# Attention layer of a graph network: two passes over halves of i, early ranks, a one-hot sort, and den on ScalarE

## The chip, the cores and the metric

The kernel runs on one core of one Trainium2 chip. The metric is the device time of one execution in microseconds (us), the median of several runs.

## The reference

```python
h = maximum(layernorm(x), 0)                       # x: 2048 x 128
XW = h @ W                                         # W: 128 x 128
s_col = XW @ a[0, :128];  s_row = XW @ a[0, 128:]
Z1 = leaky_relu(s_row[:, None] + s_col[None, :], 0.01)
den = exp(Z1)                                      # 2048 x 2048
num = adj @ den                                    # adj: 2048 x 2048
att = where(num != 0, den / num, 0)
out = x + adj @ (att @ XW)
```

All data are float32. adj has about 0.8% non-zero entries, but the kernel treats it as dense.

## The kernel before

The full product adj @ den is avoided. exp(leaky_relu(s+c)) is one product of a term of the row and a term of the column for s+c > 0, and another for s+c < 0. The 2048 columns are sorted by c (`rank`), and for a block J of 128 sorted columns each row k is below the block's sign change, above it, or among its members. Members need a matmul with their own `den` (128x128); all others are summed up in two carry rows for each block. So num for all blocks comes out of S = 32 slot steps. Each step takes up to R = 126 member rows and two carry rows of adj transposed (`adj_t_dram`, 128 rows of 8 KB), gathered by an indirect DMA into one of the RING = 4 buffers of `ring`, and multiplied by `den_now` (C = 4 matmuls of 128x512, the `slots` of TensorE, L492). VectorE adds each result into `big[:, J]` (`add`, L882), which holds num of sorted block J by all i. A step whose member list does not fill 126 slots gathers row 0 in the free ones, with a weight of zero. From step T = 16 on, one block J = s - 16 is complete in each step: ScalarE makes 1 over num squared (`inverse`: Square L631, Ln L634, Exp L636), VectorE multiplies (`scale` L890, then `att` L897, both in place over `big[:, J]`), and TensorE sums att by XW (`product`, L514), LAG = 3 steps behind. SyncE reloads adj transposed into `big[:, J]`, and the final stage (L566) multiplies it by the sums.

Ahead of the steps:

- The layernorm, XW and the scores (`table` holds XW, c, s and later w = exp of c).
- TensorE turns the 16 row tiles of adj (`turn_adj`, L335), ScalarE copies them to `big` (L581), and SyncE stores `big` to `adj_t_dram` in 16 pieces of 1 MB (L232). SyncE's queue is in order: 16 loads, 16 stores, 16 reloads.
- VectorE counts ranks (L733, L738), one tile at a time from c of all columns (`col_bc`), which TensorE spreads over the partitions (`col_scores`, L399) after the row scores (L392).
- GpSimd scatters the rows of `table` to DRAM by rank (L270, 16 indirect DMAs), and reads them back sorted (L275). w of the sorted columns is spread by TensorE through `diag` (L861, L475) into `w_bc`.
- VectorE works out which node sits in which slot (L758 to L855, one chain of small operations, each of which waits for the one before), with matmuls for the prefix sums (L441, L442) and to put the numbers in slot order (`pick_row`, L461). TensorE makes the carry rows (`carries`, L449, 32 outputs wide, four tiles t at a time beside each other), folds them (L469), and ScalarE stores them (L617).

`big`, `ring` and the `reg_` tiles fill nearly all of the on-chip memory, so tiles share places. The order on every engine is the order in which the code is written; semaphores tie them. `link` in the code waits for the operation before it.

Of the kernel before, what the change touches and what calls it, by code (L numbers as in the profile page):

```python
# [32 lines left out]
def build_gnn(nc, x, adj, w, a, out):  # L33
# [8 lines left out]
    COL_C, COL_S, COL_W, FX = FO, FO + 1, FO + 2, FO + 3  # L42
# [6 lines left out]
    LAG = 3  # L49

    EARLY = 1

# [3 lines left out]
    RANK_FROM = 11  # L56
    RING = 4
    H = N // 2

# [4 lines left out]
    with ExitStack() as ctx:  # L64
# [6 lines left out]

        adj_t_dram = nc.dram_tensor("adj_t_dram", (N + 2 * T, N), F32, kind="Internal").ap()
        adj_t_rows = adj_t_dram[0:N, :].rearrange("(t p) i -> p t i", p=P)
        adj_t_halves = adj_t_dram.rearrange("k (h i) -> (k h) i", h=2)
        table_dram = nc.dram_tensor("table_dram", (N, FX), F32, kind="Internal").ap()
# [3 lines left out]


        big = sb("big", [P, T, N])

# [5 lines left out]
        table = sb("table", [P, T, FX])  # L88

        x_sb = reg_w[:, :].rearrange("p (t f) -> p t f", f=P)  # L90
        pick_row = reg_w[:, :].rearrange("p (t r) -> p t r", r=P)
# [3 lines left out]
        diag = reg_sq[:, :].rearrange("p (t r) -> p t r", r=P)  # L95
        square = reg_sq
        col_bc = reg_n
        c_diag = reg_n[:, :].rearrange("p (t r) -> p t r", r=P)
        scaled = reg_n

# [17 lines left out]
        fold = sb("fold", [P, 2 * T])  # L118
# [3 lines left out]
        iota_tile = sb("iota_tile", [P, T])  # L122
        iota_chunk = sb("iota_chunk", [P, T])
        node = sb("node", [P, T])
        prow = sb("prow", [P, 1])
        row_flag = sb("row_flag", [P, 4])
        a_t = sb("a_t", [P, 2])
# [4 lines left out]
        smax = sb("smax", [P, 1])  # L132
# [4 lines left out]
        rank_u = sb("rank_u", [P, T], U32)  # L137
        slot_idx = sb("slot_idx", [P, S], U32)
        half_idx = sb("half_idx", [P, 2, EARLY], U32)
        slot_gp = sb("slot_gp", [P, S])  # L140
        slot_p = sb("slot_p", [P, S])
        w_inv = sb("w_inv", [P, T])
# [3 lines left out]
        den_now = sb("den_now", [P, RING, P])  # L146

        xw_now = sb("xw_now", [P, RING, FO])
        before, after, iota_row, w_rep = [xw_now[:, k, :] for k in range(4)]
# [4 lines left out]
        carry_w = temp(T, 2 * T)  # L154

# [5 lines left out]
        zeros = den_now[:, 2:4, :].rearrange("p k n -> p (k n)").bitcast(BF16)  # L161
        stats = row_bc[:, 0:6 * T].rearrange("p (t n) -> p t n", n=6)
# [6 lines left out]
        wide = ring[:, 3, 2 * TOTAL:2 * TOTAL + S * T].rearrange("p (s b) -> p s b", b=T)  # L169
        tied = den_now[:, 0, :].bitcast(BF16)  # L170
        carry_parts = ring[:, 0, :]
        carry_sb = ring[0:2 * T, 1, :]


        sum_t = ring[:, 0, :]
# [826 lines left out]
```

## Time and profile before

| what | value |
|---|---|
| median of 3 runs | 361.23 us (359.96 to 362.61) |
| the profiled execution | 360.28 us |
| its span, first to last instruction | 358.1 us |
| TensorE busy | 315.2 us (88% of the span) |
| VectorE busy | 246.5 us (69%) |
| ScalarE busy | 153.1 us (43%) |
| GpSimd busy | 70.2 us (20%) |
| bytes moved by DMA | 89.70 MB, mean 250 GB/s |

The span leaves 2.2 us of the profiled execution outside, and this execution lies 0.95 us below the median. In the profile PE is TensorE's matmuls, DVE VectorE, ACT ScalarE, POOL GpSimd, SP SyncE. A matmul of float32 data is two instructions in it, a float32 transpose and a bfloat16 matmul are one. L12 is line 12 of the kernel.

### The profile page before, as it was taken

Reading aid. Unit: us, or ns where it says so; the run is one execution under the profiler, and the core shown is the slowest. Engines: PE = TensorE matmul, PEld = TensorE weight load, DVE = VectorE, ACT = ScalarE, POOL = GpSimd, SP = SyncE. Lnnn points to the kernel's source line nnn. Section 1 sums busy time; section 2 is a strip of 40 time slices with the busy share of each in tenths; the row PEclk is TensorE's granted clock in tenths of the full one; section 3 lists DMA queues with packets and bytes.
Section 4 is the critical chain, followed back from the end, with each engine's and each line's share of the span. In section 5 each row is a group of like instructions: output and inputs, shape, how many; then the busy total and the mean of one; then the engine's idle time right before and its main releaser. Section 6 shows DMA issues by size and latency. Waiting matters only on the chain.

```text
span 358.1 us, 4128 instructions
## 1 busy us (share of the span) xinstructions
PE 315.2 (88%) x1192; PEld 155.8 (44%) x1193; DVE 246.5 (69%) x427; ACT 153.1 (43%) x188; POOL 70.2 (20%) x82
## 2 busy tenths in 40 slices
PE   7999886297806999999949999999999989999995
PEld 2787775224202444444414444344444435444442
DVE  2971799889103788889999999999999973000001
ACT  1558796001304000000298888888899860000000
POOL 2000000377116223223220221342312000000000
PEclk9999998589967999999996999999999999999999
DMA  7988899999996889888861678767743477000002
GB/s 256 422 302 328 307 369 371 397 366 351 352 328 213 356 299 318 307 288 318 313 242 48 237 304 338 294 248 304 309 193 124 178 285 234 0 2 29 0 29 59
DMA packets 17875, 89.70 MB, mean 250 GB/s; under 512 B 1698, under 2 KB 3876, under 8 KB 9764
## 3 DMA queue, kind: packets, MB, share of 16 engines
q1 hardware_dynamic: 12276, 53.55, 40.5%
q0 software_dynamic: 5536, 35.70, 27.1%
q10 hardware_dynamic: 48, 0.26, 0.2%
q8 instruction: 8, 0.13, 0.1%
q14 instruction: 7, 0.06, 0.1%
HBM read 70.35 MB, written 19.16 MB: 250 GB/s over the span
## 4 chain that ended last, share of the span: by engine, by line
PE 41%; DVE 19%; issue 12%; POOL 5%; DVEq 4%; DMA 3%; ACT 3%; ACTq 0%; POOLq 0%
PE ps L492 19%; PE ps L566 15%; POOL table_dram L270 5%; DVE big L882 5%; DVE big L897 5%; DMA table<-table_dram 3%; PE ps L514 3%; DVE reg_w L733 3%; DVEq L876 3%; DVE reg_sq L733 3%; PE ps L475 2%; DVE den_now L738 1%; DVE reg_n L890 1%; PE ps L504 1%; ACT reg_sq L634 1%
## 5 line engine op out<-in xcount | busy, mean ns | idle before, releaser
L492 PE MATMUL ps<-ring,den_now 128*128 128x512 f32 x248 | 118.3, 604 | 6.5 <-DVE big L882 6.4
L882 DVE SCALAR_TENSOR_TENSOR big<-big,goes_on,ps 128x512 f32 (+1 forms) x98 | 82.0, 882 | 6.6 <-PE ps L492 5.6
L492 PEld LDWEIGHTS ps<-ring,den_now 128*128 128x128 f32 x248 | 46.5, 192 | 70.5 <-issue 47.5
L514 PE MATMUL ps<-big,xw_now 128*128 (+1 forms) x128 | 65.2, 604 | 1.4 <-DVE big L897 1.4
L631 ACT ACTIVATE reg_sq<-big 128x1024 f32 (+1 forms) x32 | 33.6, 1049 | 71.7 <-DVE big L882 70.2
L566 PE MATMUL ps<-big,ring 128*128 128x512 f32 x128 | 55.4, 592 | 0.0
L283 POOL DMA_INDIRECT ring<-adj_t_dram,slot_idx x31 | 31.2, 1006 | 103.8 <-PE ps L492 99.0
L897 DVE TENSOR_TENSOR big<-reg_n,reg_sq 128x1024 f32<-128x1024 f32 (+1 forms) x32 | 38.9, 1216 | 2.1 <-ACT reg_sq L636 2.0
L890 DVE SCALAR_TENSOR_TENSOR reg_n<-row_bc,w_inv,big 128x1024 f32<-128x1024 f32 x32 | 39.7, 1273 | 0.1
L979 DVE TENSOR_TENSOR ring<-ps,ring 128x512 f32<-128x512 f32 x4 | 2.8, 691 | 53.7 <-PE ps L556 53.7
L514 PEld LDWEIGHTS ps<-big,xw_now 128*128 128x128 f32 x128 | 24.7, 195 | 33.8 <-issue 31.6
L634 ACT ACTIVATE reg_sq<-reg_sq,eps_col 128x1024 f32<-128x1024 f32 x32 | 36.8, 1150 | 1.1
L581 ACT COPY big<-ps 128x512 f32<-128x512 f32 x64 | 32.5, 617 | 10.1 <-PE ps L335 10.1
L566 PEld LDWEIGHTS ps<-big,ring 128*128 128x128 f32 x128 | 24.1, 190 | 29.2 <-issue 28.9
L636 ACT ACTIVATE reg_sq<-reg_sq 128x1024 f32<-128x1024 f32 x32 | 33.8, 1057 | 1.1
L335 PE MATMUL ps<-ident,ring 128*128 128x128 f32 x256 | 30.8, 274 | 2.8 <-ACT big L581 1.8
L335 PEld LDWEIGHTS ps<-ident,ring 128*128 128x128 f32 x256 | 28.1, 141 | 5.4 <-issue 3.6
L650 ACT COPY ring<-ps 128x512 f32<-128x512 f32 x4 | 2.3, 586 | 59.2 <-PE ps L566 59.2
L270 POOL DMA_INDIRECT table_dram<-table,rank_u x16 | 17.8, 1110 | 26.1 <-DVE rank_u L748 21.5
L299 POOL TENSOR_SCALAR xw_now<-table 128x128 f32<-128x128 f32 x16 | 15.7, 984 | 16.8 <-PE ps L514 16.4
L872 DVE TENSOR_SCALAR den_now<-reg_w,slot_gp,slot_p 128x128 f32 x32 | 11.0, 342 | 7.2 <-issue 7.2
L475 PE MATMUL ps<-reg_sq,ones 128*128 128x512 f32 x8 | 5.4, 837 | 11.7 <-DVE reg_sq L861 11.7
(166 smaller groups left out, 204.9 us busy)
## 6 DMA issues: line engine op xcount, KB each, us to landing
ring<-in_adj SPq DMA_DIRECT2D x16, 1024.0 KB, 7.4
adj_t_dram<-big SPq DMA_DIRECT2D x16, 1024.0 KB, 6.7
big<-adj_t_dram SPq DMA_DIRECT2D x16, 1024.0 KB, 5.1
table<-table_dram POOLq DMA_DIRECT2D x1, 1048.0 KB, 12.0
out<-ring SPq DMA_DIRECT2D x4, 256.0 KB, 2.3
ring<-adj_t_dram,slot_idx POOLq DMA_INDIRECT x31, 6.7
table_dram<-table,rank_u POOLq DMA_INDIRECT x16, 5.7
adj_t_dram<-ring ACTq DMA_DIRECT2D x1, 256.0 KB, 7.6
```

Source lines behind the costliest of these rows:

```text
L270: nc.gpsimd.indirect_dma_start(out=table_dram, out_offset=bass.IndirectOffsetOnAxis(ap=rank_u[:, t:t + 1], axis=0), in_=table[:, t, :], in ...
L335: last = nc.tensor.transpose(ps[:, C + g, k * P:(k + 1) * P], ring[:, r % RING, t * P:(t + 1) * P], ident[:])
L492: nc.tensor.matmul(ps[:, c, :], den_now[:, k, :], ring[:, k, c * CH:(c + 1) * CH], start=True, stop=True).then_inc(num_done, 1)
L514: nc.tensor.matmul(ps[:, C + c, :], xw_now[:, s, :], big[:, J, c * CH:(c + 1) * CH], start=False, stop=False, skip_group_check=True).then_ ...
L566: last = nc.tensor.matmul(ps[:, C + c, :], att_sum[:, t, :], big[:, t, c * CH:(c + 1) * CH], start=(t == 0), stop=(t == T - 1))
L581: nc.scalar.copy(big[:, g * G:(g + 1) * G, r * P:(r + 1) * P], ps[:, C + g, :].rearrange("p (k i) -> p k i", k=G)).then_inc(adj_sb, 1)
L631: nc.scalar.activation(half, big[:, J, h * H:(h + 1) * H], ACT.Square).then_inc(squared, 1)
L634: nc.scalar.activation(half, half, ACT.Ln, bias=eps_col[:, 1:2]).then_inc(logged, 1)
L636: nc.scalar.activation(half, half, ACT.Exp, scale=-1.0).then_inc(recip_ok, 1)
L882: V.scalar_tensor_tensor(out=part, in0=part, scalar=goes_on[:, bass.ds(s, 1)], in1=ps[:, c:c + n, :].rearrange("p b n -> p (b n)"), op0=AL ...
L890: V.scalar_tensor_tensor(out=scaled[:, half], in0=row_bc[:, half], scalar=w_inv[:, bass.ds(J, 1)], in1=big[:, J, half], op0=ALU.max, op1=A ...
L897: V.tensor_tensor(big[:, J, h * H:(h + 1) * H], scaled[:, h * H:(h + 1) * H], square[:, h * H:(h + 1) * H], ALU.mult).then_inc(att_ok, 1)
```

## The change

Line numbers below are those of the changed kernel.

1. **Two passes.** The S = 32 slot steps are run twice, first for the left half of i (1024 columns), then for the right: STEPS = 64 half steps, each of a gather of 4 KB rows, two matmuls (L511) and one addition of 128x1024 (L902). adj transposed lies in two DRAM tensors. The first needs only row tiles 0 to 7. The left half's eight stores go out together, the right half's first when all is turned and the rest one for every two half steps. The ring has HALF_RING = 8 half buffers.
2. **Blocks.** Each of the 32 half blocks e is scaled at half step 16 + 2e for e < 16 and 32 + e after that, its `att` comes two and its `product` three half steps later (L522). The final stage is split into the part over the first eight tiles, which is interleaved with the last products, and the rest (L542).
3. **Early ranks.** c is spread ahead of the row scores, without `c_diag` (L407), and the ranks start behind it. The largest s comes from a reduction over all partitions on GpSimd (L296) instead of VectorE's.
4. **One-hot sort.** w and the node number are put in sorted order by TensorE (L476), from one-hots of the rank's low part (L308, 16 operations of GpSimd) and high part (VectorE). XW times w is stored unsorted (L304), and each sorted block of it is gathered when it is needed (`gather_xw`, L312). The scatter, the read back and `diag` are gone.
5. **Carries** are four matmuls of 256 columns beside each other for each tile, which need no fold.
6. **den** is made by ScalarE (L640, Relu with scale and bias), six half steps ahead.
7. **Empty slots** get an index above the gather's bound.

```diff
+    COUNTS_AFTER = {7: (0, 1), 8: (2,), 9: (3, 4), 10: (5, 6), 11: (7, 8), 12: (9, 10), 13: (11, 12, 13, 14)}
+    HALF_RING = 2 * RING
+    DEN_LEAD = 6
+    STEPS = 2 * S
+    def scale_step(e):
+        return 2 * e + T if e < T else S + e
+    def att_step(e):
+        return scale_step(e) + 2
+    def product_step(e):
+        return scale_step(e) + LAG
...
+            for k in range(PIECES):
+                if k:
+                    sp.wait_ge(num_done, 2 * k * HC)
+                store_piece(1, k)
...
-            for t in range(T):
-                nc.gpsimd.indirect_dma_start(
-                    out=table_dram, out_offset=bass.IndirectOffsetOnAxis(ap=rank_u[:, t:t + 1], axis=0),
-                    in_=table[:, t, :], in_offset=None).then_inc(table_stored, 16)
-            pool.wait_ge(table_stored, 16 * T)
-            pool.dma_start(table[:], table_dram.rearrange("(t p) f -> p t f", p=P)).then_inc(table_loaded, 16)
...
+            pool.wait_ge(lo_ok, 1)
+            for t in range(T):
+                nc.gpsimd.tensor_scalar(lo_hot[:, t, :], iota_row, lo[:, t:t + 1], None,
+                                        ALU.is_equal).then_inc(lo_hot_ok, 1)
...
+                if g >= HALF_RING:
+                    pool.wait_ge(num_done, (g - HALF_RING + 1) * HC)
+                if g == HALF_RING - 1:
+                    pool.wait_ge(carry_stored[1], 64)
+                if g == S:
+                    pool.wait_ge(adj_t_stored[1], 16 * PIECES)
+                nc.gpsimd.indirect_dma_start(
+                    out=half_slots[k], out_offset=None, in_=adj_t[h],
+                    in_offset=bass.IndirectOffsetOnAxis(ap=slot_idx[:, s:s + 1], axis=0),
+                    bounds_check=N + 2 * T - 1, oob_is_err=False).then_inc(gathered[k], 16)
...
+                while atts < BLOCKS and att_step(atts) <= g:
+                    att(atts)
+                    atts += 1
+                while scales < BLOCKS and scale_step(scales) <= g:
+                    scale(scales)
+                    scales += 1
```

TensorE between the slot numbers and the first slot matmul, before: one short stretch of carries, the fold, w through `diag`.

```order
L449 MATMUL ps<-big,reg_n 32x512 x48
L461 MATMUL ps<-reg_sq,reg_w 128x96 x16
L449 MATMUL ps<-big,reg_n 32x512 x16
L469 MATMUL ps<-ring,fold 32x512 x4
L475 MATMUL ps<-reg_sq,ones 128x512 x4
L480 MATMUL ps<-den_now 128x512 x4
L504 MATMUL ps<-ring,den_now 128x512 x4
```

The same place in the changed kernel:

```order
L462 MATMUL ps<-big,reg_n 32x256 x64
L476 MATMUL ps<-reg_sq,reg_w 128x32 x16
L462 MATMUL ps<-big,reg_n 32x256 x24
L484 MATMUL ps<-reg_sq,reg_w 128x96 x16
L493 MATMUL ps<-ident,w_sorted 128x128 x16
L462 MATMUL ps<-big,reg_n 32x256 x40
L511 MATMUL ps<-ring,den_now 128x512 x40
```

The sort (L476) stands behind the left half's carries (x64), the spreading of w (L493) behind the picks, and 40 carry matmuls of the right half now stand between it and the first slot matmul.

VectorE in the late steps, before: two additions and two `att` in turns, then both `scale` of the next block, then den.

```order
L882 SCALAR_TENSOR_TENSOR big<-big,goes_on,ps 128x1024
L897 TENSOR_TENSOR big<-reg_n,reg_sq 128x1024 [waits recip_ok,scaled_ok]
L882 ISA [waits num_done]
L882 SCALAR_TENSOR_TENSOR big<-big,goes_on,ps 128x1024
L897 TENSOR_TENSOR big<-reg_n,reg_sq 128x1024 [waits recip_ok,scaled_ok]
L890 SCALAR_TENSOR_TENSOR reg_n<-row_bc,w_inv,big 128x1024 [waits num_added,att_ok] x2
```

In the changed kernel, two half steps around the 48th:

```order
L902 SCALAR_TENSOR_TENSOR big<-big,goes_on,ps 128x1024
L919 TENSOR_TENSOR big<-reg_n,reg_sq 128x1024 [waits recip_ok,scaled_ok]
L911 SCALAR_TENSOR_TENSOR reg_n<-row_bc,w_inv,big 128x1024 [waits att_ok,num_added]
L896 TENSOR_LOAD block_int
L896 ISA x2
L902 ISA [waits num_done,num_added]
L902 SCALAR_TENSOR_TENSOR big<-big,goes_on,ps 128x1024
```

den has left the queue, and an `att` stands behind the addition of its own half step, whose slot matmuls it so waits for.

TensorE from half step 19 on, in the changed kernel: one product (L522) for two half steps of slot matmuls (L511), where before a slot matmul and a product matmul took turns.

```order
L511 MATMUL ps<-ring,den_now 128x512 x40
L522 MATMUL ps<-big,table 128x512 x2
L511 MATMUL ps<-ring,den_now 128x512 x4
L522 MATMUL ps<-big,table 128x512 x2
L511 MATMUL ps<-ring,den_now 128x512 x4
```

The product comes behind the slot matmuls of half steps 18 and 19 (the 37th to the 40th), and so on behind every second half step.

## Rows read from the trace of the kernel before

**Rows 1.** The chain that ended last: shares of the span by line

```profile
PE ps L492 19%; PE ps L566 15%; POOL table_dram L270 5%; DVE big L882 5%; DVE big L897 5%; DMA table<-table_dram 3%; PE ps L514 3%; DVE reg_w L733 3%; DVEq L876 3%; DVE reg_sq L733 3%; PE ps L475 2%; DVE den_now L738 1%; DVE reg_n L890 1%; PE ps L504 1%; ACT reg_sq L634 1%
```

**Rows 2.** Windows: length, busy time by engine, TensorE clock, DMA share, GB/s

```profile
45.00:100.00 55.00, 38.45 (x374) 22.75 (x374) 43.28 (x126) 19.21 (x37) 19.27 (x18) 0.88 0.97 366
116.50:178.00 61.50, 61.34 (x143) 26.88 (x144) 53.02 (x89) 1.16 (x2) 16.06 (x18) 1.00 0.88 314
178.00:262.00 84.00, 77.83 (x171) 32.50 (x169) 83.86 (x84) 73.97 (x70) 21.27 (x20) 0.96 0.67 260
262.00:353.30 91.30, 89.68 (x227) 40.40 (x227) 35.91 (x36) 29.31 (x29) 4.36 (x3) 1.00 0.28 98
```

**Rows 3.** Timeline ahead of the steps: start, length, what, idle before

```profile
41.79 2.35 DVE L733 TENSOR_SCALAR_CACHE_REDUCE reg_w<-reg_n,c_nat 128x2048 bf16<-128x2048 f32 x1
67.27 0.17 DVE L748 CAST rank_u<-rank 128x16 uint32<-128x16 f32 x1
67.75 1.22 POOL L270 DMA_INDIRECT table_dram<-table,rank_u  x1 [21.54 <-DVE rank_u L748]
90.97 0.18 DVE L855 TENSOR_SCALAR goes_on<-goes_on 128x32 f32<-128x32 f32 x1
107.58 0.25 DVE L859 RECIPROCAL w_inv<-table 128x16 f32<-128x16 f32 x1 [16.43 <-DMA table<-table_dram]
116.48 3.67 PE L504 MATMUL ps<-ring,den_now 128*128 128x512 f32 x8 [1.67 <-issue]
```

**Rows 4.** Timeline of TensorE, ScalarE and SyncE's queue while adj is turned

```profile
18.90 3.81 PE L380 MATMUL ps<-w_aug,reg_sq 128*128 128x130 f32 x32 [0.17 <-DVE reg_sq L696]
45.72 7.86 ACT L581 COPY big<-ps 128x512 f32<-128x512 f32 x16
48.85 50.05 SPq L232 DMA_DIRECT2D adj_t_dram<-big  x16
```

**Rows 5.** Groups of instructions: count, busy us, mean ns of one

```profile
L449 PE MATMUL ps<-big,reg_n 128*32 128x512 f32 x128 | 15.1, 626 | 0.0
L335 PE MATMUL ps<-ident,ring 128*128 128x128 f32 x256 | 30.8, 274 | 2.8 <-ACT big L581 1.8 <-DMA ring<-in_adj 0.9
L461 PE MATMUL ps<-reg_sq,reg_w 128*128 128x96 f32 x32 | 3.8, 277 | 2.0 <-DVE reg_sq L830 2.0
L299 POOL TENSOR_SCALAR xw_now<-table 128x128 f32<-128x128 f32 x16 | 15.7, 984 | 16.8 <-PE ps L514 16.4
L283 POOL DMA_INDIRECT ring<-adj_t_dram,slot_idx x31 | 31.2, 1006 | 103.8 <-PE ps L492 99.0 <-PE ps L504 3.9 <-issue 0.9
L872 DVE TENSOR_SCALAR den_now<-reg_w,slot_gp,slot_p 128x128 f32 x32 | 11.0, 342 | 7.2 <-issue 7.2
```

**Rows 6.** Two stretches of the chain: start, length, what

```profile
123.74 54.33 PE ps L492 x126
297.45 27.47 PE ps L566 x64
```

**Rows 7.** Timeline of one late step, VectorE, ScalarE, GpSimd

```profile
236.30 2.47 DVE L890 SCALAR_TENSOR_TENSOR reg_n<-row_bc,w_inv,big 128x1024 f32<-128x1024 f32 x2
238.94 1.27 DVE L882 SCALAR_TENSOR_TENSOR big<-big,goes_on,ps 128x1024 f32 x1
240.14 1.21 DVE L897 TENSOR_TENSOR big<-reg_n,reg_sq 128x1024 f32 x1
239.76 1.15 ACT L634 ACTIVATE reg_sq<-reg_sq,eps_col 128x1024 f32<-128x1024 f32 x1
240.56 1.27 POOL L299 TENSOR_SCALAR xw_now<-table 128x128 f32<-128x128 f32 x1
```

**Rows 8.** Timeline around 290 us: a product, and a copy that waits for one

```profile
290.60 1.95 PE L514 MATMUL ps<-big,xw_now 128*128 128x512 f32 x4 [0.27 <-DVE big L897]
295.75 0.69 DVE L968 COPY ring<-ps 128x512 f32<-128x512 f32 x1 [0.17 <-PE ps L514]
```

**Rows 9.** DMA issues: KB each, median us from issue to landing

```profile
ring<-adj_t_dram,slot_idx POOLq DMA_INDIRECT x31, 6.7
```

More of the change, by code:

```diff
@@ L145, in build_gnn @@
         goes_on = sb("goes_on", [P, S])
-        den_now = sb("den_now", [P, RING, P])
-        xw_now = sb("xw_now", [P, RING, FO])
-        before, after, iota_row, w_rep = [xw_now[:, k, :] for k in range(4)]
+        den_now = sb("den_now", [P, HALF_RING, P])
+        before, after, iota_row, w_rep = [den_now[:, 4 + k, :] for k in range(4)]
         bound_in = temp(T)
@@ L324, in _ @@
+            pool.wait_ge(xw_stored, 16)
+            pool.wait_ge(node_sorted_ok, 1)
+            pool.wait_ge(adj_turned, T * C)
+            pool.wait_ge(slots_ok, 1)
+            pool.wait_ge(carry_stored[0], 64)
+            pool.wait_ge(adj_t_stored[0], 16 * PIECES)
+            for g in range(STEPS):
+                gather(g)
+                if g >= HALF_RING and g % 2 == 0 and g < HALF_RING + 2 * T:
+                    gather_xw((g - HALF_RING) // 2)
         @block.tensor
@@ new lines, in _, with slots @@
+                last.then_inc(w_bc_done, 1)
+            carries(1, 6, range(6, T))
+            def slots(g):
+                k, b = g % HALF_RING, g % 2 * HC
+                if g == 0:
+                    pe.wait_ge(w_bc_ok, C)
+                    pe.wait_ge(slots_ok, 1)
+                    pe.wait_ge(carry_sb_ok, 1)
+                pe.wait_ge(den_ok, g + 1)
+                pe.wait_ge(gathered[k], 16 * (g // HALF_RING + 1))
+                if g >= 2:
+                    pe.wait_ge(num_added, g - 1)
+                for c in range(HC):
+                    nc.tensor.matmul(ps[:, b + c, :], den_now[:, k, :], half_slots[k][:, c * CH:(c + 1) * CH],
+                                     start=True, stop=True).then_inc(num_done, 1)
@@ new lines, in product @@
+            def product(e):
+                h, J = e // T, e % T
+                if h == 0:
+                    pe.wait_ge(xw_gathered[J], 16)
+                if e == T:
+                    pe.wait_ge(carry_sb_ok, 2)
+                pe.wait_ge(att_ok, e + 1)
+                for c in range(HC):
+                    nc.tensor.matmul(ps[:, C + h * HC + c, :], table[:, J, 0:FO],
+                                     big[:, J, h * H + c * CH:h * H + (c + 1) * CH],
+                                     start=(J == 0), stop=(J == T - 1), skip_group_check=True).then_inc(att_used, 1)
@@ new lines, in copy_sums @@
+            def copy_sums(h):
+                for c in range(HC):
+                    act.wait_ge(att_used, (h + 1) * T * HC - HC + c + 1)
+                    nc.scalar.copy(sum_t[h][:, c * CH:(c + 1) * CH], ps[:, C + h * HC + c, :]).then_inc(sum_t_part, 1)
+            act.wait_ge(slots_ok, 1)
+            act.wait_ge(w_bc_ok, C)
+            for g in range(DEN_LEAD):
+                den(g)
+            e = 0
+            for g in range(STEPS):
+                if g + DEN_LEAD < STEPS:
+                    den(g + DEN_LEAD)
+                while e < BLOCKS and scale_step(e) <= g:
+                    inverse(e)
+                    e += 1
+                if g == product_step(T - 1) + 1:
+                    copy_sums(0)
@@ L974, in _ @@
+            while atts < BLOCKS:
+                att(atts)
+                atts += 1
+            scale_sums(1)
             dve.wait_ge(x_loaded, 16)
```

689 lines of the change are left out of this document (306 added, 383 removed).

## The prediction

> **What bounds the kernel now.** I read the chain of waits first. TensorE's slot matmuls and final matmuls lead it, with a piece for the scatter of `table` and its read back [rows 1]. The windows then divide the span into four parts [rows 2]. Up to 116.5 us the slot steps have not begun. From 116.5 to 178 TensorE is busy for 61.34 of 61.50 us, so these steps go at its pace. From 178 to 262 VectorE is busy for 83.86 of 84 us and TensorE loses about 6. After 262 TensorE works nearly alone. The pace of a 128x512 float32 matmul, two instructions, is 2 x 54.33/126 = 0.862 us in the slots and 2 x 27.47/64 = 0.858 in the final stage [rows 6]. I take 0.859. The change keeps all 256 of these: 128 slot, 64 product and 64 final matmuls, 219.9 us. What can change is when they start, and how often TensorE waits.
>
> Before, they start at 116.48 [rows 3] and the last ends near 353.3, 4.8 us from the end. These 236.8 us hold 219.9 of large matmuls and 2.6 of transposes, so TensorE lost 14.3 us.
>
> **The start.** The ranks begin at 41.79 and are ready at 67.27; the slot numbers come at 90.97, but w has to wait for the scatter and the read back until 107.58 [rows 3]. This goes. What is late next?
>
> - Ranks. XW ends at 18.90 + 3.81 = 22.7. Spreading c is 16 small matmuls of the same two instructions, 3.8 us, then a copy of 0.7 [rows 8] and three small operations: the ranks begin at 27.8 instead of 41.8. They take 24.7 us by themselves, but now they outrun the turning of adj. A rank needs the count matmuls, which stand behind row tiles in TensorE's queue, and each tile needs 7.86/4 = 2.0 us of copies on ScalarE [rows 4]. ScalarE takes up tile 3 at about 28.6, and before tile 13 it has ten tiles (20), four score copies (2.3), the exponentials with a table load (2.7) and the large one (2.0): tile 13 is turned at 56.7. The last counts, comparison and rank operations add 1.6: ranks at 58.3, 9 us sooner.
> - Slot numbers. The same chain took 23.7 us from ranks to slot numbers. It gets ten more small operations ahead and behind (3.0), and tiles 14 and 15 now stand among its prefix matmuls on TensorE (2 x 1.9). The numbers by step are ready at 74.4, but `pick_row` takes the place of the one-hots, so it waits for the sort.
> - The sort. TensorE turns tile 15 until 66.3, then runs the left carries: 128 instructions. Now 128 of twice the width take 15.1 us [rows 5]. At half of it they would take 7, at the pace at which a transpose is issued (30.8/256 = 0.12 us [rows 5]) 14 to 15. I take 9, near the first, because four of these stand beside each other and each loads only 32 columns. GpSimd's 16 one-hots start at 61.3; at 0.6 us each they end at 71, before the carries. The sort has 32 instructions like those of the picks, 3.8 us [rows 5]: 79.1.
> - Then `pick_row` and the three products (4.1), picks (3.8), spreading w (3.8), and the remaining 80 carry instructions (5.6): 96.4. ScalarE's queue holds one copy and four DMA issues of about 0.36 ahead of the first den: with the load of a block number, 0.75 us, the first slot matmul starts at **99**. The slot numbers are there at 90, gathers land after 6.7 us [rows 9], so neither is late. The left stores end near 80: 16.8 MB of loads and 8.4 MB of stores at 366 GB/s [rows 2].
>
> So the start moves by 17.5 us. The bounds: 96 if narrow matmuls halve exactly, 107 if they are bound by issue.
>
> The reduction over partitions on GpSimd has no near row; its result must be there when TensorE has turned tile 6, at 38, and it starts at 27.6, so up to 10 us cost nothing. The Trainium skill, "GPSIMD Engine Reference", section "Cross-partition — where GPSIMD wins", gives 247.7 us for this reduction of 2048 columns; 16 columns would be 1.9 us by proportion, an estimate, and hidden. No row here shows it.
>
> **The first sixteen half steps.** A half step is 1.72 us of TensorE and needs 0.524 MB of gathered rows; every second one releases a store of 1.05 MB. That is 1.05 MB in 1.72 us, 610 GB/s, where the trace shows 366 at a DMA share of 0.97 [rows 2]. By the reference's inputs, one block has 1385 of the 2048 member rows, so half steps 0 to 12 and 14 are full or nearly so and skipping empty rows saves nothing before half step 13. Seven gathers are in the ring before the steps start; the eighth waits for the right carries, until about 104. By then 2 of 7 store pieces have gone. Up to half step 14, 3.8 MB of gathers and 5.2 MB of stores remain: 9.0/0.365 = 24.7 us, so half step 14 starts at about 129.5 with its landing, where TensorE could be at 99 + 14 x 1.72 = 123.1. Loss 6.5 us (3 if the gathers get more than half of the bandwidth, 10 at 330 GB/s). GpSimd's own pace is no worse: a gather is 1.01 us [rows 5] and 0.3 between two, and an XW gather comes with every second, 1.95 us for each half step.
>
> **Half steps 19 to 50.** Here is a wait that the order creates. Product e stands behind the slot matmuls of half steps g-1 and g, and needs `att` of e, which VectorE makes behind its addition of g-1. From the start of slots g-1: 1.72 for them, 0.20 until VectorE starts (it shows 0.17 [rows 8]), 1.20 to the start of `att`, 1.21 for it [rows 7], 0.1 back to TensorE (0.27 at most [rows 8]), together 4.42 us, when TensorE has been free since 3.44. It waits 0.98 us with each of the 16 products: 15.7 us. VectorE can't run ahead, since it has nothing to do before the slots are done. In the kernel before, the late steps hide this behind four alternating matmul pairs.
>
> **Half steps 51 to 63.** Each has an addition, `att` and `scale`: 1.20 + 1.25 (the `scale` waits for the end of `att`) + 1.20 = 3.64 us of VectorE [rows 7] against 3.44 of TensorE. ScalarE has 3.24 of its three passes (1.15 for the middle one [rows 7]) and den: between 0.25 and 0.6, by VectorE's 0.34 [rows 5] and a copy of four times the width of 0.59; 3.6 us, about equal. Loss 16 x 0.2, and about 1 where the pattern changes: 4 us. The last two `att` and the last reciprocal hide behind final matmuls (6.9 us a group). The sums of the right half can't: transposes, VectorE's 1.3 us and the way back, 1.7 us. Removed den from VectorE gives 11 us of work back [rows 5], which counts nowhere else, for the late steps are now bound as said.
>
> **Sum.** 99 + 219.9 + 16 transposes of sums (1.8) + three groups of four (1.3) + the tail (4.8) + 6.5 + 15.7 + 4 + 1.7 = 354.7. With 2.2 outside the span: **357 us**, against 360.3 for the profiled execution and 361.2 for the median. The start gains 17.5 us, and new waits, 28 against 14 before, give most of it back.
>
> **Rivals.**
>
> - *Shorter collision* (faster): gathers win their share from the stores and the narrow matmuls halve exactly. Then 3 us instead of 6.5, a start at 96, and 1 to 3 from waits that I counted apart and that overlap: 348 us. For it: the stores are paced by TensorE, so a slow step also holds them back. Against it: 610 GB/s is far above what any window shows. 20%.
> - *GpSimd's one-hots become the bound* (slower): in late steps the same GpSimd operation of 128x128 takes 1.27 us beside VectorE's work [rows 7], mean 0.98 [rows 5]. At 1.27, 16 end at 81.6 instead of 71, the sort at 85.4 instead of 79.1, and all behind it is 6.3 us late: 363 to 364. It decides from 0.85 us for one on. Against it: VectorE's operations are 0.4 us long here, not 1.2, and leave gaps. 12%. The Trainium skill, "GPSIMD Engine Reference", section "Specifications", says that GpSimd shares its interfaces to the memory with VectorE, with contention when that has two inputs there, as nearly every operation of this stretch has; by that rule this rival would be the likelier.
> - *Narrow matmuls are bound by issue* (slower): 0.11 us for each of 208 instead of 0.07, 8 us on the path: 365. It decides from 0.09. 13%.
> - *The skip does nothing*: rows with an index out of bounds are still transferred. Then half steps 13 to 16 stay full while the stores still go, about 3 us: 360. Later half steps have 0.52 MB for 3.1 us, which fits. 8%.
> - *A loop that I took for hidden is not* (block numbers loaded on ScalarE, 0.4 us for each den): ScalarE needs 4.0 in the last 16 half steps, 6 us: 363. 7%.
>
> **Chances.** My forecast of 357 (352 to 362) has 40%. The range that holds 8 in 10 goes from 346, below the first rival, to 367, above the slowest of the others. A measurement of this kernel tells changes of over 1%, 3.6 us. Faster by more than that (under 357.6) is the first rival and a good half of my own case: 0.45. Within 1%: 0.28. Slower (over 364.8): the slow rivals and their sums, 0.27.
>
> **What would show it.** First slot matmul (L511) at 99, ranks at 58, sorted w copied at 83. Waits of L511 for gathers in half steps 9 to 14, 6 us in all. L522 waits for VectorE 16 times, 1 us each: if these are missing, that step is wrong. From half step 51, periods of 3.65 us with VectorE busy without gaps. The prediction falls as a whole if TensorE's clock drops in the many short waits: now it is 1.00 in the steady windows and 0.96 with a few waits of up to 4 us [rows 2].

## The result, and the profile after

| | before | changed kernel |
|---|---|---|
| median | 361.27 us (359.96 to 362.61, 4 runs) | 365.50 us (365.35 to 366.13, 4 runs) |
| ratio | | 1.0131 [1.0101, 1.0160] |
| profiled execution, its span | 360.28, 358.1 us | 365.35, 363.5 us |
| TensorE, VectorE busy | 315.2, 246.5 us | 319.2, 232.0 us |
| ScalarE, GpSimd busy | 153.1, 70.2 us | 180.0, 102.0 us |
| bytes moved by DMA | 89.70 MB | 73.50 MB |

The change makes the kernel 1.3% slower. I had predicted 357.0, 1.2% faster. The measured time is inside the range that was to hold 8 in 10 (346 to 367), outside the 352 to 362 around my forecast, and on the wrong side of before.

The chain that ended last, shares of the span by line, answers to [rows 1]:

```profile
PE ps L511 18%; PE ps L522 15%; PE ps L542 15%; DVE big L919 6%; PE ps L462 4%; PE ps L353 4%; DMA ring<-adj_t,slot_idx 3%; DVEq L896 2%; DVE reg_w L754 2%; DVE den_now L759 2%; DMA reg_w<-in_x 2%; DVE reg_sq L754 1%; DVE big L902 1%; DVE reg_w L716 1%; PE ps L398 1%
```

The scatter is gone. L919 (`att`) is the largest VectorE line, and a gather has entered. The timeline ahead of the half steps (start, length, what, idle before), which answers to [rows 3]:

```profile
27.43 0.34 POOL L296 CROSS_LANE_REDUCE top<-s_nat 128x1 f32<-128x16 f32 x1 [24.53 <-DVE s_nat L738]
27.48 2.35 DVE L754 TENSOR_SCALAR_CACHE_REDUCE reg_w<-reg_n,c_nat 128x2048 bf16<-128x2048 f32 x1
...
58.65 0.17 DVE L768 TENSOR_TENSOR rank<-rank,ps 128x16 f32<-128x16 f32 x1
...
61.80 10.57 POOL L308 TENSOR_SCALAR reg_w<-den_now,lo 128x128 f32<-128x128 f32 x16 [11.79 <-DVE lo L786]
66.87 7.11 PE L462 MATMUL ps<-big,reg_n 128*32 128x256 f32 x128
...
97.03 0.49 ACT L640 ACTIVATE den_now<-reg_w,slot_np,slot_gp 128x128 f32 x1 [2.71 <-issue]
...
97.78 8.54 PE L511 MATMUL ps<-ring,den_now 128*128 128x512 f32 x15 [3.90 <-ACT den_now L640]
```

Ranks start at 27.5 (27.8 predicted) and are ready at 58.8 (58.3). The left carries take 7.1 us for 128, 0.056 each, the lower end of my bounds. The half steps begin at 97.78, 18.7 us sooner than before.

The windows (length, busy by engine, TensorE clock, DMA share, GB/s), which answer to [rows 2], show where this goes first:

```profile
82.00:91.00 9.00, 9.00 (x100) 8.26 (x100) 5.66 (x22) 2.35 (x4) 1.53 (x2) 1.00 0.02 6
91.00:98.00 7.00, 3.10 (x57) 1.71 (x50) 0.00 (x0) 1.18 (x3) 5.48 (x6) 1.00 0.90 302
98.00:107.00 9.00, 9.00 (x17) 3.51 (x17) 3.88 (x4) 4.61 (x10) 4.15 (x6) 0.81 0.86 320
107.00:116.00 9.00, 9.00 (x21) 3.39 (x20) 6.49 (x6) 2.47 (x5) 6.87 (x8) 1.00 1.00 367
116.00:125.00 9.00, 7.40 (x17) 2.69 (x16) 5.75 (x5) 1.97 (x4) 6.87 (x8) 1.00 1.03 418
125.00:134.00 9.00, 6.11 (x13) 2.06 (x13) 3.88 (x4) 1.48 (x3) 5.95 (x7) 1.00 1.01 398
134.00:143.00 9.00, 7.22 (x16) 2.41 (x14) 6.67 (x7) 5.91 (x7) 5.80 (x6) 1.00 0.36 120
```

The DMA engines stand idle from 82 to 91 and are full from 107 to 134, when TensorE is down to 6.1 of 9 us. The granted clock is 0.81 in the window behind TensorE's 3.9 us wait. Shorter windows show where it is low:

```profile
98.00:100.00 2.00, 2.00 (x4) 0.87 (x4) 0.00 (x0) 1.54 (x4) 0.09 (x1) 0.68 1.02 399
100.00:102.00 2.00, 2.00 (x3) 0.67 (x2) 1.26 (x1) 1.55 (x4) 0.28 (x1) 0.50 0.98 389
```

0.50 is the lower of the clock's two levels, and the first two half steps run mostly at it. The chain of waits in the full stretch:

```profile
109.44 9.91 DMA ring<-adj_t,slot_idx
...
119.44 1.96 PE ps L511 x4
121.39 0.68 issue
122.07 1.96 PE ps L511 x4
```

A gather issued at 109.44 lands after 9.91 us. Behind it TensorE stands still before each of half steps 12 to 17, for 0.52 to 1.37 us. The profile names no releaser for these ("issue"); the run with free stores below shows that they belong to the full DMA engines. Before that, VectorE's timeline shows another loop:

```profile
103.36 1.28 DVE L902 SCALAR_TENSOR_TENSOR big<-big,goes_on,ps 128x1024 f32 x1 [1.34 <-PE ps L511]
105.08 1.28 DVE L902 SCALAR_TENSOR_TENSOR big<-big,goes_on,ps 128x1024 f32 x1 [0.43 <-PE ps L511]
106.96 1.28 DVE L902 SCALAR_TENSOR_TENSOR big<-big,goes_on,ps 128x1024 f32 x1 [0.60 <-PE ps L511]
...
110.56 1.28 DVE L902 SCALAR_TENSOR_TENSOR big<-big,goes_on,ps 128x1024 f32 x1 [0.60 <-PE ps L511]
```

From the first of these additions to the fifth it is 7.20 us, 1.80 for a half step, where its four matmul instructions alone give 1.72. VectorE is idle between them, waiting for TensorE. TensorE in turn has two places for its results and uses them by turns, so it can't begin half step g + 2 before addition g is done.

From half step 19 on, TensorE and VectorE in the timeline, one pair:

```profile
149.67 1.95 PE L522 MATMUL ps<-big,table 128*128 128x512 f32 x4 [1.06 <-DVE big L919]
151.46 3.60 PE L511 MATMUL ps<-ring,den_now 128*128 128x512 f32 x8
153.55 1.28 DVE L902 SCALAR_TENSOR_TENSOR big<-big,goes_on,ps 128x1024 f32 x1 [1.64 <-PE ps L511]
154.75 1.22 DVE L919 TENSOR_TENSOR big<-reg_n,reg_sq 128x1024 f32<-128x1024 f32 x1
156.12 1.96 PE L522 MATMUL ps<-big,table 128*128 128x512 f32 x4 [1.06 <-DVE big L919]
```

The wait that I forecast is there, 16 times with 1.06 or 1.07 us. The list of waits has 18 of them (total, times, longest), as it counts one of 0.27 before the first product and one of 0.84 in the late half steps:

```profile
PE ps L522 <- DVE big L919: 18.2, 18, 1.1
```

The period is 6.45 us (149.67 to 156.12); I had 6.14. The last product of the pattern is at 246.51, 103.3 us after the first at 143.22. The granted clock stays at 1.00 over all of these short waits. In the last half steps VectorE has no gaps, and its three operations set 3.72 us (258.82 to 262.54; 3.64 predicted):

```profile
258.82 1.27 DVE L902 SCALAR_TENSOR_TENSOR big<-big,goes_on,ps 128x1024 f32 x1
260.01 1.22 DVE L919 TENSOR_TENSOR big<-reg_n,reg_sq 128x1024 f32<-128x1024 f32 x1
261.33 1.29 DVE L911 SCALAR_TENSOR_TENSOR reg_n<-row_bc,w_inv,big 128x1024 f32<-128x1024 f32 x1
```

The large matmuls and the transposes of the sums are the same 222.5 us as before. From the first slot matmul to the end of the last final one (358.4), 260.6 us pass, so TensorE now loses 38 us against 14. The start gave 18.7, the waits took 24.

### The profile page after: what moved, and what is told of

Read it like the earlier page. It is cut to its first block, busy times and chain, and to the rows that moved or that the text cites. A ratio compares the mean times of both kernels' runs of the same rounds, so it can differ in the third digit from the quotient of the medians.

```text
span 363.5 us, 4473 instructions
## 1 busy us (share of the span) xinstructions
PE 319.2 (88%) x1391; PEld 164.6 (45%) x1391; DVE 232.0 (64%) x349; ACT 180.0 (50%) x251; POOL 102.0 (28%) x116
## 2 busy tenths in 40 slices
DMA packets 24986, 73.50 MB, mean 202 GB/s; under 512 B 6530, under 2 KB 8964, under 8 KB 22916
## 4 chain that ended last, share of the span: by engine, by line
PE 64%; DVE 17%; issue 7%; DMA 4%; ACT 3%; DVEq 2%; ACTq 1%; POOL 0%; POOLq 0%; SPq 0%
PE ps L511 18%; PE ps L522 15%; PE ps L542 15%; DVE big L919 6%; PE ps L462 4%; PE ps L353 4%; DMA ring<-adj_t,slot_idx 3%; DVEq L896 2%; DVE reg_w L754 2%; DVE den_now L759 2%; DMA reg_w<-in_x 2%; DVE reg_sq L754 1%; DVE big L902 1%; DVE reg_w L716 1%; PE ps L398 1%
## 5 line engine op out<-in xcount | busy, mean ns | idle before, releaser
L511 PE MATMUL ps<-ring,den_now 128*128 128x512 f32 x256 | 119.1, 604 | 10.1 <-issue 5.5
L902 DVE SCALAR_TENSOR_TENSOR big<-big,goes_on,ps 128x1024 f32 x64 | 81.8, 1278 | 53.2 <-PE ps L511 53.2
L326 POOL DMA_INDIRECT ring<-adj_t,slot_idx x64 | 64.6, 1010 | 102.7 <-PE ps L511 74.6
L511 PEld LDWEIGHTS ps<-ring,den_now 128*128 128x128 f32 x256 | 47.7, 192 | 76.0 <-issue 70.2
L522 PE MATMUL ps<-big,table 128*128 128x512 f32 x128 | 62.5, 610 | 18.3 <-DVE big L919 18.2
L542 PE MATMUL ps<-big,row_bc 128*128 128x512 f32 x128 | 56.3, 594 | 2.0 <-DVE row_bc L926 1.3
L650 ACT ACTIVATE reg_sq<-big 128x1024 f32<-128x1024 f32 x32 | 33.7, 1054 | 34.4 <-DVE big L919 22.4
L640 ACT ACTIVATE den_now<-reg_w,slot_np,slot_gp 128x128 f32 x64 | 30.9, 487 | 35.4 <-PE ps L511 22.6
L522 PEld LDWEIGHTS ps<-big,table 128*128 128x128 f32 x128 | 22.1, 189 | 57.8 <-issue 48.4
L589 ACT COPY big<-ps 128x512 f32<-128x512 f32 x64 | 32.8, 624 | 16.2 <-PE ps L353 16.2
L919 DVE TENSOR_TENSOR big<-reg_n,reg_sq 128x1024 f32<-128x1024 f32 x32 | 39.0, 1219 | 1.0 <-ACT reg_sq L654 1.0
L542 PEld LDWEIGHTS ps<-big,row_bc 128*128 128x128 f32 x128 | 24.0, 190 | 31.7 <-issue 30.1
L312 POOL DMA_INDIRECT table<-xw_dram,node_sorted x16 | 19.1, 1193 | 4.9 <-PE ps L511 2.4
L462 PE MATMUL ps<-big,reg_n 128*32 128x256 f32 x256 | 16.1, 412 | 0.0
```

The source lines that it names most:

```text
L326: nc.gpsimd.indirect_dma_start(out=half_slots[k], out_offset=None, in_=adj_t[h], in_offset=bass.IndirectOffsetOnAxis(ap=slot_idx[:, s:s + ...
L511: nc.tensor.matmul(ps[:, b + c, :], den_now[:, k, :], half_slots[k][:, c * CH:(c + 1) * CH], start=True, stop=True).then_inc(num_done, 1)
L522: nc.tensor.matmul(ps[:, C + h * HC + c, :], table[:, J, 0:FO], big[:, J, h * H + c * CH:h * H + (c + 1) * CH], start=(J == 0), stop=(J == ...
L542: last = nc.tensor.matmul(ps[:, c, :], att_sum[:, t, :], big[:, t, c * CH:(c + 1) * CH], start=(t == 0), stop=(t == T - 1))
L589: nc.scalar.copy(big[:, g * G:(g + 1) * G, r * P:(r + 1) * P], ps[:, C + g, :].rearrange("p (k i) -> p k i", k=G)).then_inc(adj_sb, 1)
L650: nc.scalar.activation(sq, big[:, J, h * H:(h + 1) * H], ACT.Square).then_inc(squared, 1)
```

## The experiments

All ratios are to the kernel before, with their 95% intervals. That kernel itself took 361.6 us beside the first four runs, 361.7 beside the next four and 360.0 beside the last two, so across these groups the ratios compare better than the times. Line numbers of the second experiment, and of the one with three edits, are 3 lower than those of the changed kernel.

**Product one half step later.** 

```diff
-    LAG = 3
+    LAG = 4
```

> One number changed in the new kernel: the products of TensorE come four half steps behind their scale instead of three, so each stands behind slot matmuls whose addition is not the one that its att waits for. Theory (the order makes the wait): the 17 waits of 1.07 us for att and the slower restart behind each go, a pair of half steps takes 5.2 us instead of 6.45, and the time falls by 16 to 20 us, to 346 to 350. Rival (the pair is held by the chain addition, att, scale on VectorE, or by the two PSUM pairs): the period stays near 6.4 and the time changes by less than 3 us; the wait only moves to the slot matmuls.

Measured: 348.18 us, 0.9629 [0.9588, 0.9671]. The chain of waits is TensorE alone:

```profile
149.35 1.72 PE ps L522 x4
151.07 3.43 PE ps L511 x8
154.50 1.72 PE ps L522 x4
```

The period is 5.15 us, three times 1.717. So nothing but the wait for `att` stood in it, and one constant is worth 17.3 us. The 16 periods alone save 20.8. Of that, 0.7 is lost ahead of the first product (143.95) and 2.6 behind the last one of the pattern, where TensorE waits 3.71 us before L542, and the granted clock is 0.65 from 274 to 278.

**Right-hand stores not throttled.**

```diff
             for k in range(PIECES):
-                if k:
-                    sp.wait_ge(num_done, 2 * k * HC)
                 store_piece(1, k)
```

> The right half's eight stores no longer wait for slot matmuls; all are issued when adj is turned, into the stretch where the DMA engines now move 6 GB/s. Theory (the stores collide with the gathers): the slot matmuls of half steps 11 to 17 no longer wait for rows, and the first product starts 6 to 8 us sooner; time 357 to 360. Rival (the gathers are late by their own latency and by GpSimd's 1.95 us for each half step): the same waits stay, gain under 2 us.

Measured: 365.20 us, 1.0098 [1.0061, 1.0135], no different from the changed kernel. But two effects cancel. The first slot matmul stands at 104.04 instead of 97.78, and from there to the first product it is 38.9 us instead of 45.4: the collision of the stores with the gathers is gone, and it was worth 6.5 us. The late start is in ScalarE's timeline (the middle line is from the chain of waits):

```profile
95.40 5.92 ACTq L621 DMA_DIRECT2D adj_t<-ring  x4
...
101.41 1.50 ACTq L636
...
103.29 0.49 ACT L637 ACTIVATE den_now<-reg_w,slot_np,slot_gp 128x128 f32 x1 [7.92 <-issue]
```

The same four DMA issues took 1.73 us in the changed kernel. Here they take 5.92, the load of the block number behind them 1.50, and den stands behind both. That the DMA engines are full does not explain it: their share was 0.96 beside the fast issues of the changed kernel, and 1.01 here.

This run also shows what 20 half steps cost without the collision. From the first slot matmul to the first addition it is 3.67 us where 2.09 is usual: the granted clock is 0.50 from 104 to 106, behind a wait of 9.11 us, and that costs 1.6. The next 16 additions start 1.80 apart, 1.3 more than at 1.72. The first `scale` and `att`, and an addition that TensorE waits for, cost 1.7. With 34.3 of matmuls the sum is 38.9.

**Rows of empty slots not skipped.** The free slots' indices stay inside the bound, so that they are fetched (their weight is zero).

```diff
-    SKIP = 4.0 * N
+    SKIP = 1.0
```

> An empty slot gets row 0 as its index instead of one above the bound, so nothing is skipped. Theory of the prediction (the skip matters only while the stores still run): 2 to 4 us slower than the new kernel, 368 to 369, and the bytes of the gathers double. Rival 1 (what is out of bounds is transferred anyway): same time and same bytes. Rival 2 (the half steps behind the 20th need the spared bandwidth too): 6 us or more slower.

Measured: 367.10 us, 1.0154 [1.0115, 1.0194], 1.6 above the changed kernel's 365.50, or 0.8 by the ratios; the intervals overlap. That is below the 368 to 369 that I expected. The gathers' queue says what the skip does (packets, MB, share), here and then in the changed kernel:

```profile
q0 software_dynamic: 10000, 35.66, 28.3%
```

```profile
q0 software_dynamic: 10000, 19.42, 16.3%
```

So a row with an index above the bound moves no bytes: 16.2 MB less, in the same number of packets. It pays where the engines are still full, from 134 to 143: 407 GB/s here against 120. The first product is at 145.13 against 143.22, but 0.6 of that is an earlier delay, as the first slot matmul is at 98.37.

**`att` ahead of the addition on VectorE.** The lag stays at 3.

```diff
-                add(g)
                 while atts < BLOCKS and att_step(atts) <= g:
                     att(atts)
                     atts += 1
+                add(g)
```

> Only VectorE's order changes: within a half step the att comes ahead of the addition, the product stays three half steps behind. Theory (the product waits because its att is queued behind an addition that waits for the latest slot matmuls): the 1.07 us waits go, like in the run with four half steps, 346 to 350. Rival (the distance to ScalarE's reciprocals is what counts): att waits for ScalarE now, holds the addition up, and the time is within 3 us of the new kernel or above it.

Measured: 346.66 us, 0.9590 [0.9554, 0.9626]. VectorE and TensorE in the timeline:

```profile
150.52 1.21 DVE L919 TENSOR_TENSOR big<-reg_n,reg_sq 128x1024 f32<-128x1024 f32 x1
151.66 1.27 DVE L902 SCALAR_TENSOR_TENSOR big<-big,goes_on,ps 128x1024 f32 x1
```

```profile
152.97 1.88 PE L522 MATMUL ps<-big,table 128*128 128x512 f32 x4
154.69 3.60 PE L511 MATMUL ps<-ring,den_now 128*128 128x512 f32 x8
```

This `att` ends at 151.73, 1.2 us before its product at 152.97, and the next product stands at 158.12. The same 5.15 us, now by VectorE's order alone, with no tile or lag added. The wait came from `att` standing behind an addition that waits for the latest slot matmuls.

**den ahead of the carries' stores on ScalarE.**

```diff
-            store_carries(1, 6)
             for g in range(DEN_LEAD):
                 den(g)
+            store_carries(1, 6)
```

> The changed kernel with one thing moved: on ScalarE the first six tiles of den are computed ahead of the four DMA issues that store the rest of the carries, instead of behind them. In the changed kernel those issues took 1.73 us beside an idle DMA, den followed at 97.0 and the first slot matmul stood at 97.78 after a wait of 3.90 us for den. Theory (that order costs the start): the first slot matmul comes 1.7 to 3.5 us sooner, at 94 to 96. What is left of it at the end depends on the rival: the half steps 10 to 19 wait for gathers that are bound by the DMA engines, and the carries' stores now start at the same time or later, so the first product (143.2 before) would not come sooner. Theory alone: 362.5 to 364; rival alone: 365 to 366. I lean to the rival for more than half of the gain.

Measured: 363.97 us, 1.0059 [1.0034, 1.0083]. TensorE in the timeline:

```profile
94.86 1.98 PE L511 MATMUL ps<-ring,den_now 128*128 128x512 f32 x4
97.29 9.22 PE L511 MATMUL ps<-ring,den_now 128*128 128x512 f32 x20 [0.45 <-DMA ring<-adj_t,slot_idx]
```

The first half step comes 2.9 us sooner, as the theory has it, and the second waits 0.45 for a gather. The clock of the window from 98 to 107 is now 1.00, where it was 0.81 behind the wait for den. But the low clock has only moved: TensorE now waits 3.87 us before 112.62, and the granted clock is 0.50 from 114 to 116. Of the 2.9 us, 1.6 are left at the first product (141.59) and 1.5 in the time (2.6 by the ratios). I had leaned to the rival, that under half would be left; half or a little more was.

**All three: den first, free stores, `att` first.**

> The changed kernel with three edits: den ahead of the carries' stores on ScalarE, the right-hand stores of big not held back by TensorE's pace, and on VectorE the attention scaling of a half step ahead of its addition. Alone the unthrottled stores gave 365.2 (steps 0 to 19 in 38.9 us instead of 45.4, but the start 6.3 us later since ScalarE's DMA issues and its block-number load became slow beside a full DMA), and the scaling first gave 346.7. Theory (the late start came from what stands ahead of den on ScalarE, and the collision is what costs steps 0 to 19): both gains add, 346.7 less 6.5 = 340, and less 1 to 3 for the start: 337 to 341. Rival (the start is late since w and the block numbers themselves, which are DMA transfers, land late beside the free stores, whatever order ScalarE keeps): the start stays at 102 to 104 and the time at 345 to 347.

Measured: 344.80 us, 0.9541 [0.9510, 0.9572]. The gains don't add. Half steps 0 to 19 take 38.8 us as with free stores, but they start at 100.43, behind this piece of the chain:

```profile
90.48 9.82 DMA ring<-adj_t,slot_idx
...
100.43 1.19 PE ps L508
```

den no longer waits behind DMA issues, but the gather of the first half step now takes 9.82 us beside the stores. The four DMA issues, now from 101.82, take 1.84 us, although the DMA engines still move 410 GB/s. The theory's 337 to 341 is missed. The rival had the time nearly right and the reason half right: it is a transfer, the gather, not w.

**The same, with additions split in two.** For half steps 0 to 15 each addition of 128x1024 becomes two of 128x512:

```diff
+                for c in range(HC):
+                    dve.wait_ge(num_done, g * HC + c + 1)
+                    part = big[:, J, c * CH:(c + 1) * CH]
+                    V.scalar_tensor_tensor(out=part, in0=part, scalar=goes_on[:, s:s + 1],
+                                           in1=ps[:, b + c, :], op0=ALU.mult, op1=ALU.add)
```

> The run with three edits (den first, free stores, scaling first) and a fourth: for half steps 0 to 15 VectorE adds a tile of slot numbers' matmul results in two instructions of 512 columns, each as soon as its own matmuls are done, instead of one of 1024 columns after all. In the changed kernel a half step of this stretch took 1.80 us: 1.28 of the addition, 0.37 from the last matmul to VectorE's start and 0.14 back to TensorE. Theory (that loop is what sets 1.80 where TensorE alone would set 1.72): the pace falls to 1.72, which gives 16 x 0.08 = 1.3 us, and the time 1 to 1.5 us below the run with three edits. Rival (TensorE's own pace or its clock sets 1.80, or the extra instruction's fixed cost eats it): within 0.3 us of that run, or above it.

Measured: 344.09 us, 0.9521 [0.9476, 0.9567]. That is 0.7 below the run without the split, with overlapping intervals: the time does not tell theory and rival apart. The trace does. VectorE, and the chain of waits:

```profile
108.44 1.54 DVE L912 SCALAR_TENSOR_TENSOR big<-big,goes_on,ps 128x512 f32 x2 [0.28 <-PE ps L509]
110.16 1.54 DVE L912 SCALAR_TENSOR_TENSOR big<-big,goes_on,ps 128x512 f32 x2 [0.18 <-DVE big L912]
```

```profile
117.92 0.59 issue
```

From 108.44 to 115.31 four half steps take 6.87 us, 1.72 each, at the same granted clock of 1.00 at which the run without the split takes 1.80. So the loop through the addition set 1.80, as the theory has it. The gain does not reach the first product (139.34 against 139.23, from a start at 99.09 against 100.43): TensorE now waits 0.59 and 0.29 us later on, and as the granted clock is 0.50 until 104 in both runs, the earlier start falls into that time.

**den on VectorE again**, added to the run with `att` first. It leaves out the subtraction and the clamp of den, so its output is not the reference's. Here L935 is den.

```diff
+                V.tensor_scalar(den_now[:, k, :], w_bc[:, bass.ds(J * P, P)], slot_gp[:, s:s + 1],
+                                slot_np[:, s:s + 1], ALU.mult, ALU.max).then_inc(den_ok, 1)
```

> The run with the scaling first (346.7 us), and den computed on VectorE instead of ScalarE, 64 tiles of 128x128; here den is only a product and a maximum with the slot's number in the place of the subtraction and the clamp, so the output is not the reference's. It tells what the change's move of den to ScalarE is worth. Theory: VectorE, which has 0.34 us x 64 = 22 us more to do by the rows of the kernel before, is idle for part of each pair of half steps, so that the first 52 half steps hide most of it, while the last 12 half steps, which go by VectorE's three operations (3.72 us each), become 0.25 to 0.35 us longer each: +3 to +4 there, and 0.2 to 0.3 us in each half step of the first ten, whose loop of addition and matmul is closed: +2 to 3. Sum: 351 to 354. Rival (all hidden, since den is asked for six half steps ahead): under 348.

Measured: 349.54 us, 0.9642 [0.9600, 0.9684], 2.9 above the run it was added to. VectorE, late half steps:

```profile
249.12 0.34 DVE L935 TENSOR_SCALAR den_now<-reg_w,slot_gp,slot_np 128x128 f32 x1
...
253.03 0.34 DVE L935 TENSOR_SCALAR den_now<-reg_w,slot_gp,slot_np 128x128 f32 x1
```

A late half step takes 3.91 us (249.12 to 253.03) instead of 3.65. From first product to the start of L542 it is 136.7 us against 132.6, 4.0 more; 12 x 0.26 = 3.1 of it are these half steps. The loss that I expected in the first ten half steps can't be read here. On VectorE den no longer stands behind ScalarE's DMA issues, so the first slot matmul is at 94.81 instead of 98.53. Half steps 0 to 19 then take 46.5 us against 44.1, with waits for gathers among them, and the first product comes 1.3 sooner (141.27). The time, 2.9 above, is the net of both. So taking den off VectorE is worth about 4 us behind the first product once the wait for `att` is gone; against it stands the later start that den's place on ScalarE makes.

**Three more stores in the idle stretch**, with den first and `att` first, and its control, the same with the changed kernel's throttle.

```diff
-                if k:
-                    sp.wait_ge(num_done, 2 * k * HC)
+                if k > 3:
+                    sp.wait_ge(num_done, 2 * (k - 3) * HC)
```

> The run with den first and scaling first, and three more of the right-hand stores of big (1 MB each) let go at once, into the 9 us from 82 to 91 in which the changed kernel's DMA engines carried next to nothing; the other four wait for TensorE's half steps 2, 4, 6 and 8, where they waited for 8, 10, 12 and 14. Free stores cost the start (first gather landed after 9.82 us instead of 5.40, first slot matmul at 100.4 instead of 97.3) and throttled ones cost the half steps 7 to 19. Theory (it is the number of bytes in flight at the two moments that counts): the first slot matmul stands at 97 to 98.5, the half steps 0 to 19 take 39 to 41.5 us, and the time is 338 to 342. Rival (three stores are still landing at 91, or the four late ones meet the gathers all the same): 343 to 346, no better than free stores at 344.8.

> The control for the other run: scaling first on VectorE and den ahead of the carries' stores on ScalarE, the right-hand stores throttled as in the changed kernel. Moving den alone gave 1.5 us (365.5 to 364.0), of which 0.5 at the first slot matmul. Theory (the two edits touch different stretches, so they add): 346.7 less 1.5, 344.5 to 346. Rival (the 1.0 us behind the start came from gathers that landed otherwise and isn't repeatable): 346.2 to 347.

Measured: 342.85 us, 0.9518 [0.9482, 0.9555], and 345.48 us, 0.9579 [0.9545, 0.9612] for the control. The windows of the first:

```profile
82.00:91.00 9.00, 9.00 (x100) 8.11 (x96) 5.90 (x24) 2.34 (x4) 1.28 (x2) 1.00 0.86 345
...
98.00:107.00 9.00, 7.62 (x17) 2.63 (x16) 5.12 (x4) 3.10 (x7) 2.32 (x3) 1.00 1.00 388
107.00:116.00 9.00, 6.13 (x11) 2.45 (x11) 3.25 (x3) 1.22 (x3) 6.84 (x7) 0.81 1.02 405
...
125.00:134.00 9.00, 9.00 (x22) 3.33 (x21) 6.89 (x6) 2.19 (x4) 6.87 (x7) 1.00 0.30 92
```

The idle stretch is used, and the DMA engines are free again by 125, not 134. The start stays early: the first half step at 94.08, the second at 96.47. (The 97.3 that I gave as first slot matmul in the expectation was the second half step of the run with den first.) But the remaining collision moves up to 98 to 116, where a gather lands after 8.97 us and the granted clock falls to 0.81, so that half steps 0 to 19 take 44.0 us, 138.09 - 94.08, against 47.6 in the control (94.78 to 142.37). Against the control, with the same two orders and the old throttle, the gain is 2.6 us.

More than that is not shown. By its ratio the run can't be told from eight free stores (0.9541), nor from those with split additions (0.9521), so the rival, no better than free stores, stands. The time of 342.85 is 0.85 above the theory's range, measured where the kernel before was 1.7 us faster too. The control's 345.48 is inside the theory's 344.5 to 346, but by the ratio it is only 0.4 us below `att` first alone (0.9590), with overlapping intervals. Its half steps begin 3.7 us sooner than that run's (94.78 against 98.53), and the first product 0.2 (142.37 against 142.61). In its chain of waits the eighth gather stands behind the carries' stores, which are now issued later and land at 102.70; it then takes 9.07 us, and TensorE waits 3.96 for it. So that the two edits add is not shown either. The run with the three early stores is 4.8% faster than before, as is the one with split additions; `att` first alone gives 4.1%.

## Why the prediction was wrong

I compare spans: 363.5 against the predicted 354.7, 8.8 us more.

- **The start** was right within 1.2 us (97.8 against 99), with two errors that partly cancel: TensorE had done the carries at 93.9 instead of 96.4, and then ScalarE's copy, DMA issues and den took 3.90 instead of 2.6. Ranks, one-hots (72.4, 71 predicted) and slot numbers (87.97, 90 predicted) came about as worked out. The rival of GpSimd's one-hots did not happen: 16 took 10.57 us, 0.66 each, beside VectorE operations of mostly two inputs. The contention that the Trainium skill ("GPSIMD Engine Reference", "Specifications") names did not decide here. Nor did narrow matmuls bound by issue: 0.056 us each for the first 128 and the last 80, not 0.11. (The 48 between them took 0.093, at a granted clock of about 0.6; TensorE was waiting for VectorE right behind them, so they cost nothing.)
- **"Half steps 19 to 50", the wait of 0.98 us**, is the step that failed most. The mechanism was right, as lag 4 and `att` first show. The size was too small. (My five terms add up to 4.43, not 4.42.) By the rows of the pair: from product to slots 1.79 (1.72 predicted), from slots g-1 to VectorE's start 2.09 (1.72 + 0.20), to `att` 1.20 (1.20), to the next product 1.37 (1.21 + 0.10). Sum 6.45 against 6.15. Of the 0.3, 0.17 is the start of VectorE: I took the pace at which matmuls follow each other for the time until their result can be read, and added 0.2 from a copy [rows 8] whose idle time counts from the end of a group. A group of 8 instructions is shown with 3.60 us where its pace is 3.43. In a closed loop that is paid every time: 16 x 0.31 = 5.0 us, the largest term of the miss. With this size alone right I would have said 362, no change.
- **"The first sixteen half steps"** failed by what I put at nothing. The stretch from first slot to first product took 45.4 us; I had 34.4 + 6.5 + 1.0 = 41.9. The run with free stores accounts for the 3.5: 1.6 for the low clock behind the wait for den (0.9 and 0.8 in the first two half steps of the changed kernel), 1.3 for the loop through the addition at 1.80 instead of 1.72, and 0.7 more for the first `scale` and `att` than the one wait that I counted. I had named a falling clock only as what would upset the forecast as a whole; it fell behind the long wait, and did not in the waits of 1.06 us. The trace of the kernel before had such a fall: behind a wait of 4.04 us for an addition the granted clock was 0.50 from 188 to 192 us.
- **The collision's size**, 6.5 us predicted and 6.5 by the free stores, is right in part by luck. I expected the waits in half steps 9 to 14, and they stand in 11 to 19, 6.2 us in all. By half step 14 only about 3.5 us were lost against free stores. I reckoned with 365 GB/s, while the full DMA engines moved 367 to 418, and I let the collision end at half step 14, while the last stores were under way until 134.
- **The last half steps** were 3.72 instead of 3.64. All behind the last pair was 117.0 us against 115.6, 1.4 more. ScalarE's block-number loads for den were hidden, as I took them to be; that rival fell.
- **The skip** saves bytes. In time it is small, 0.8 to 1.6 us and not clear of the noise, since most of the bytes it saves are saved when the DMA engines have time.

Together: -1.2 + 3.5 + 5.0 + 1.4 = 8.7, the 8.8 but for rounding. I had put the new waits at 28 us against 14, and they were 38. The forecast of "faster" hung on 4 us between two large terms, 18 gained and 14 lost, so an error of a third in the new waits turned the sign.

## What to carry to other kernels

Where engine A waits for B and B for A in every round, work the loop out from starts to starts, and take for a matmul group the time until its result is read (here 0.37 us behind the pace, not 0.2). Such a loop is worth an edit before it is worth a price: moving one operation ahead of another on VectorE gave 19 us here, where the whole change had cost 4. Ask of a long wait what it costs behind itself too: here the clock was low for about two half steps after it, 1.6 us. And before transfers are spread out by a throttle, look for an idle stretch of the DMA engines ahead of them.

## What the runs showed of the hardware

- Four DMA issues on ScalarE took 1.73 us in the changed kernel and 5.92 us behind eight free stores, and whatever stands behind them on that engine is late. Full DMA engines alone do not do it: at 101.82 in the run with three edits the four took 1.84 us at 410 GB/s. What does stays open.
- A gather of 128 rows of 4 KB landed after 4.4 us in the median of the changed kernel (2.5 to 16.1), and the ones that TensorE waited for after 9.0 to 9.9 us, while stores filled the engines.
- Behind single waits of TensorE of 3.9 us (changed kernel), 4.0 (before) and 9.1 (free stores) the granted clock was at 0.50 for some us. Over 16 waits of 1.06 us, one in each 6.45, it stayed at 1.00. In the run with three early stores it was 0.53 from 114 to 116, behind three waits of 0.80 to 2.08 us.
- A reduction over partitions on GpSimd, 128x16 to 128x1, took 0.34 us. From the Trainium skill ("GPSIMD Engine Reference", "Cross-partition — where GPSIMD wins") I had estimated 1.9; the measurement decides.
- An index above the bound of an indirect gather saves the row's bytes, but not its packet.
